# Values of a key step in two halves at two places, 256 queries a column tile

## What was changed

The values of a key step are taken in two halves of 1024 queries, each spread over all four column tiles with 256 queries a tile. In key step kt the second half of key step kt - 2 is done before j = 0, and the first half of kt - 1 before j = 2. In `o_ps` a column tile then holds other queries than before, so the store of a finished head uses two VectorE instructions in place of one.

```diff
+OQ = L // 2 // QC
...
-                nc.vector.tensor_tensor(o_sb[:].rearrange("p (q c) n -> p c q n", c=KT // QC)[:, :, :, bass.ds(slot * DH, DH)],
-                                        turned[:, :, 0:DH].rearrange("p (c q) d -> p c q d", q=QC),
-                                        rden[:]..., ALU.mult).then_inc(wide_read, 1)
+                tiles = o_sb[:].rearrange("p (h c t) n -> p h t c n", h=2, t=OQ // P)
+                for half in range(2):
+                    own = slice(half * KT // 2, (half + 1) * KT // 2)
+                    last = nc.vector.tensor_tensor(tiles[:, half, :, :, bass.ds(slot * DH, DH)],
+                                                   turned[:, own, 0:DH].rearrange("p (t c) d -> p t c d", c=QC),
+                                                   rden[:, own]..., ALU.mult)
+                last.then_inc(wide_read, 1)
...
-            def values(slot, u, kt):
+            def values(slot, u, kt, half):
-                if kt == 0:
+                if kt == half == 0:
...
-                pe.wait_ge(exp_done, slot * 2 * KT + 2 * kt + 2)
+                pe.wait_ge(exp_done, slot * 2 * KT + 2 * kt + half + 1)
                 for c in range(QC):
-                    last = nc.tensor.matmul(o_ps[VW * c:VW * (c + 1), :], vh[u][:, kt, :], probs[kt % P_BUFS][:, c * 512:(c + 1) * 512],
-                                            start=(kt == 0), stop=(kt == KT - 1), tile_position=(0, VW * c))
-                last.then_inc(pv_mm, 1)
+                    q = half * (L // 2) + c * OQ
+                    last = nc.tensor.matmul(o_ps[VW * c:VW * (c + 1), half * OQ:(half + 1) * OQ], vh[u][:, kt, :],
+                                            probs[kt % P_BUFS][:, q:q + OQ],
+                                            start=(kt == half == 0), stop=(kt == KT - 1 and half == 1), tile_position=(0, VW * c))
+                if half:
+                    last.then_inc(pv_mm, 1)
+
+            def values_behind(slot, u, kt, half):
+                if kt >= 0:
+                    values(slot, u, kt, half)
+                elif not known(slot, 0):
+                    values(slot - 1, (u - 1) % HEAD_BUFS, KT + kt, half)
...
                     for j in range(QC):
+                        if j == 0:
+                            values_behind(slot, u, kt - 2, 1)
+                        if j == 2:
+                            values_behind(slot, u, kt - 1, 0)
                         if searched(slot, kt):
...
                         scores(slot, u, kt, j)
-                    if kt:
-                        values(slot, u, kt - 1)
-                    elif not known(slot, 0):
-                        values(slot - 1, (u - 1) % HEAD_BUFS, KT - 1)
...
-            values(SLOTS - 1, HEAD_BUFS - 1, KT - 1)
+            values(SLOTS - 1, HEAD_BUFS - 1, KT - 2, 1)
+            values(SLOTS - 1, HEAD_BUFS - 1, KT - 1, 0)
+            values(SLOTS - 1, HEAD_BUFS - 1, KT - 1, 1)
```

More of the change, by code:

```diff
@@ L1196, in take_o @@
                 dve.wait_ge(rden_done, slot + 1)
-                nc.vector.tensor_tensor(o_sb[:].rearrange("p (q c) n -> p c q n", c=KT // QC)[:, :, :, bass.ds(slot * DH, DH)],
-                                        turned[:, :, 0:DH].rearrange("p (c q) d -> p c q d", q=QC),
-                                        rden[:].rearrange("p (c q) -> p c q", q=QC).unsqueeze(3).broadcast_to([P, KT // QC, QC, DH]),
-                                        ALU.mult).then_inc(wide_read, 1)
+                tiles = o_sb[:].rearrange("p (h c t) n -> p h t c n", h=2, t=OQ // P)
[3 more added lines that the diff above has]
+                                                   turned[:, own, 0:DH].rearrange("p (t c) d -> p t c d", c=QC),
+                                                   rden[:, own].rearrange("p (t c) -> p t c", c=QC).unsqueeze(3).broadcast_to(
+                                                       [P, OQ // P, QC, DH]), ALU.mult)
+                last.then_inc(wide_read, 1)
             def take_turned(use, k, c):
```

## The computation

```python
# x: (2, 2048, 256); 16 heads of 16; all float32
q, k, v = heads_of(layernorm(x) @ w_qkv + b_qkv)
w = softmax(rope(q) @ rope(k).T / 4)               # per (batch, head): 2048 x 2048
attn = merge_heads(w @ v) @ w_out + b_out
idx = argmax(layernorm(x) @ sign(tile_sigs).T)     # one of 8 experts for each token
out = x + attn + (layernorm(x) @ W[idx] + b)
```

## Baseline

| what | before |
|---|---|
| time, median of 3 (lowest to highest) | 1659.74 us (1658.8 to 1661.86) |
| the profiled execution: its time, its span | 1656.36 us, 1654.6 us |
| mean granted TensorE clock | 0.965 of full |
| TensorE matmul busy, whole span | 1471.4 us (89%) |
| VectorE busy, whole span | 1305.7 us (79%) |
| ScalarE busy, whole span | 1281.6 us (77%) |
| 600 to 900 us: TensorE, VectorE, ScalarE busy | 274.07, 244.75, 258.99 us of 300 |
| 600 to 900 us: granted clock | 0.99 |

### Profiler output for the unedited kernel

One profiled execution on the slowest core, in us unless ns is written; L12 is line 12 of the kernel. 1 busy time (PEld: TensorE's weight loads), 2 busy tenths in 40 slices (PEclk: granted clock), 3 DMA queues, 4 the chain that ended last, 5 costly groups with the idle time before them and its releaser, 6 DMA issues. The chain is left out here.

```text
span 1654.6 us, 32781 instructions
## 1 busy us (share of the span) xinstructions
PE 1471.4 (89%) x9207; PEld 455.2 (28%) x9207; DVE 1305.7 (79%) x2850; ACT 1281.6 (77%) x1606; POOL 333.6 (20%) x445
## 2 busy tenths in 40 slices
PE   6787898888999899998999899989998999998889
PEld 4444212222222222222222222222222222222217
DVE  6897798888888788887888788878887888887607
ACT  3333239999888888887888888888898888888985
POOL 5665206310011001100110011001110011001505
PEclk9898659999999999999999999999999999999999
DMA  6333400321012112211221122111120122110206
GB/s 218 114 118 108 129 1 2 79 49 38 23 43 54 32 39 55 55 39 40 55 55 39 41 55 55 39 40 42 44 53 23 30 53 55 26 32 25 86 1 204
DMA packets 67611, 94.60 MB, mean 57 GB/s; under 512 B 17990, under 2 KB 52438, under 8 KB 67171
## 3 DMA queue, kind: packets, MB, share of 16 engines
q1 hardware_dynamic: 52384, 59.01, 13.3%
q0 software_dynamic: 10512, 29.44, 6.5%
q10 hardware_dynamic: 4530, 3.90, 0.8%
HBM read 67.74 MB, written 24.15 MB: 56 GB/s over the span
## 5 line engine op out<-in xcount | busy, mean ns | idle before, releaser
L1120 ACT ACTIVATE probs<-st_ps 128x1024 f32<-128x1024 f32 x1024 | 999.1, 1027 | 59.3 <-PE st_ps L1357 58.9
L1147 DVE TENSOR_REDUCE chunk_max<-wide_ps 128x1 f32<-128x512 f32 x1276 | 821.4, 685 | 173.5 <-PE wide_ps L1344 162.4
L1357 PE MATMUL st_ps<-q_st,k_st 51*128 51x512 f16 x2048 | 668.5, 387 | 1.3 <-ACT probs L1120 0.2
L1371 PE MATMUL o_ps<-probs,vh 128*32 128x512 f32 x4096 | 550.9, 610 | 0.7 <-ACT probs L1120 0.7
L1344 PE MATMUL wide_ps<-k_st,q_st 48*128 48x512 f16 x1276 | 424.9, 392 | 51.9 <-DVE chunk_max L1147 32.9
L1344 PE MATMUL wide_ps<-f_st,q_st 48*128 48x512 f16 x768 | 306.0, 400 | 74.6 <-ACT apart_abs L1089 49.5
L1089 ACT ACTIVATE apart_abs<-wide_ps 128x512 f32<-128x512 f32 x384 | 230.3, 600 | 162.8 <-PE wide_ps L1344 133.6
L1153 DVE CUSTOM_DVE_ANT_0 fold_sum<-wide_ps,apart_abs 128x512 bf16<-128x512 f32 x384 | 262.1, 683 | 11.6 <-PE wide_ps L1344 8.6
L1027 POOL COPY vh<-v_sb 128x256 f32 (+1 forms) x32 | 12.5, 396 | 961.6 <-ACT o_acc L1106 958.5
L1344 PEld LDWEIGHTS wide_ps<-k_st,q_st 48*128 48x128 f16 x1276 | 110.1, 94 | 324.7 <-DVE chunk_max L1147 179.1
L1344 PEld LDWEIGHTS wide_ps<-f_st,q_st 48*128 48x128 f16 x768 | 71.3, 93 | 432.9 <-DVE chunk_max L1147 205.0
(11 more groups left out here) (146 smaller groups left out, 963.7 us busy)
## 6 DMA issues: line engine op xcount, KB each, us to landing
q_st<-qk_parts SPq DMA_DIRECT2D x192, 64.0 KB
k_st<-qk_parts SPq DMA_DIRECT2D x192, 64.0 KB
qk_parts<-parts SPq DMA_DIRECT2D x16, 512.0 KB, 2.9
ffn_sorted<-y_tile SPq DMA_DIRECT2D x40, 128.0 KB, 3.8
xn<-xn_sb SPq DMA_DIRECT2D x8, 512.0 KB, 3.6
xc_sb<-in_L_attn_x_dram SPq DMA_DIRECT2D x32, 128.0 KB, 2.6
out_dram<-y_sb SPq DMA_DIRECT2D x32, 128.0 KB, 2.4
x_sb<-in_L_attn_x_dram ACTq DMA_DIRECT2D x6, 512.0 KB, 3.5
```

The lines of the kernel that those rows point to most:

```text
L1120: nc.scalar.activation(probs[kt % P_BUFS][:, half * (L // 2):(half + 1) * (L // 2)], st_ps[half][:], ACT.Exp, scale=scale).then_inc(exp_do ...
L1147: nc.vector.tensor_reduce(maxima[:, qt, j:j + 1], wide_ps[k % WIDE][:], AX_X, ALU.max).then_inc(wide_read, 1)
L1357: mm = nc.tensor.matmul(st_ps[half][:, c * 512:(c + 1) * 512], k_st[u][HALF:HALF + RA, kt * P:(kt + 1) * P], q_st[u][HALF:HALF + RA, j * 5 ...
L1371: last = nc.tensor.matmul(o_ps[VW * c:VW * (c + 1), :], vh[u][:, kt, :], probs[kt % P_BUFS][:, c * 512:(c + 1) * 512], start=(kt == 0), st ...
```

## On the chip

The edit saved 3.0% of the run time.

| what | before | after |
|---|---|---|
| time, median (lowest to highest), measured together | 1660.8 us (1658.8 to 1661.92) | 1611.05 us (1607.98 to 1613.94) |
| the profiled execution's span | 1654.6 us | 1606.8 us |
| mean granted TensorE clock | 0.965 | 0.962 |
| regular key step (median of its kind) | 2.39 to 2.40, one in four 2.49 us | 2.21 us |
| key step with a feed-forward product | 3.45 us | 3.27 us |

The ratio is 0.9701, 95% interval [0.9676, 0.9727]: 49.7 us less. The last three rows of the table are read from the starts of the scores in the timelines: the length of a key step runs from its first scores matmul to that of the next; a regular one has no transpose, no feed-forward and no start or end of a head in it. The attention's key steps are 47 us shorter and the span is 48, so the gain is made in the key steps.

A forecast was written before the change was run, and what follows sets the result against it. No engine was taken as full; TensorE, ScalarE and VectorE hold one another up through search and score banks. Waits removed less blocks added gave 65 us over 512 key steps, halved to 28 us less: 1632 us, between 1580 and 1685.

The forecast's parts named there:

- The direction: Attention stage: splitting the 1.0 us piece in which TensorE gives the others nothing makes the kernel faster; chance 0.64 by over 0.2%.
- The price of the second block: TensorE in attention: 0.15 us to leave, 0.09 to enter, up to 0.24 a key step, 27 us of the 300.
- slack: TensorE in attention: has slack when the others are full, leaving 15 to 22 of the added 27 us.
- The gain from the waits: Attention, 600 to 900 us: two thirds of ScalarE's 38 us and some of VectorE's go, together 30 to 35 us.
- the net gain of a key step: Attention: about 0.13 us less a key step, 65 us over 512, halved for chained waits and TensorE becoming fullest: 28 us.
- The other side: Attention: TensorE full at 2.71 us, 0.06 us a key step lost, about 1690 us; slower by over 0.2%: chance 0.29.

## Looking back

### Why the prediction was right, and which term was too small

The main cause of the outcome: before, the whole values block (the matmuls of a key step's probabilities by the head's values), 1.00 us, lay inside a ring through the search banks, and the change leaves only half of it there. Four searches a key step share three banks, so the ring runs from a search through VectorE's read, the search that reuses the bank, and the block to the next search: 2.49 us a key step (2.40 where ScalarE reads), with TensorE's own work only 1.97 us. After, the ring is about 2.07 us (1.18 from a search to the one that reuses its bank, 0.89 to the next over half a block) and TensorE's own work, 2.21 us, sets the length of a regular key step. TensorE's idle time before the searches fell from 26.0 to 4.9 us in 300, and the time from 1660.8 to 1611.05 us. Two runs show that both parts are needed: the two halves left together at the old place took 1664.8 us, and the whole block moved to between j = 1 and j = 2, the second and the third of a key step's four pairs of a search and a scores matmul, took 1723.0 us, each against 1658.8 before.

- **The direction was right and for a related reason.** I said that TensorE's 1.0 us piece in which the others get nothing new is what costs, and that cutting it would give more than the second block takes. It did.
- **The price of the second block was right.** I put 0.15 us to leave a block and 0.09 to enter it, 0.24 us a key step. Measured were 0.23 with two blocks, and with four blocks the key step was 2.71 us, 0.25 more for each further one. I let slack hide 5 to 12 of the 27 us that this makes in 300; in the regular key steps, where TensorE is now full, it hides none. By the Trainium skill (TensorEngine Tiling (Array Packing), Key Properties) a change of the tiling mode drains TensorE; the trace agrees, since two halves that stand together without such a change last 1.00 us, as the whole block, and two halves apart 1.14.
- **The gain from the waits was named by the wrong rows.** I expected two thirds of ScalarE's 38 us of waits in 300 us to go, and some of VectorE's. ScalarE's went from 38.0 to 31.2, and VectorE's rose from 32.1 to 37.9. The time came back on TensorE, in the idle time before its searches' matmuls. I had read the 84.2 us for which searches wait for VectorE's maxima as slack to hide the second block. They are waits of weight loads, and they tell neither slack nor gain: they fell to 34.2 us with the change, but also to 46.9 with the halves together, where nothing was gained.
- **The term that was too small is the net gain of a key step.** I had 0.13 us, took half of it "because the waits are chained and TensorE becomes the fullest engine", and came to 28 us less over 512 key steps (half of the 65 us is 32.5; the 28 is a slip). Measured was 0.09 us on the average of all key steps, 49.7 us in all. Chained waits are a reason for the opposite of halving: in a ring, what is taken out of one member comes off the period in full, down to the next limit. A regular key step fell from 2.40 or 2.49 to TensorE's 1.97 + 0.24 = 2.21 us, by 0.18 to 0.28, more than even the 0.13. This could have been read from the timeline of before: three distances of 0.22, one of 0.31, one block of 1.00 and the price of the second. But 0.2 us times 512 would have been as wrong, some 108 us: eleven of a head's sixteen key steps gave 65 us, and the other five took 18 back, 9 in the one where VectorE's work for the next head's shift sets the length and some 6 at the turns of the loop. So the forecast lay in the right order of size also because one error, too little for a regular key step, was partly offset by another, the same gain for all of them.
- **The other side didn't happen, and I had its number from the wrong place.** I feared TensorE full at 2.47 + 0.24 = 2.71 us. The 2.47 was the mean busy time of all key steps, with feed-forward products and transposes in it and modelled ends, compared with a mean period of 2.70 that has them too. A regular key step had 1.97 us of work in 2.40 to 2.49.
- **Luck was in it.** I hadn't asked between which scores the second block stands. One place earlier, before j = 1, the kernel took 1730 to 1752 us; evenly spaced before j = 1 and j = 3 it took 1694.0: both slower than before. A block between the two scores that one exponential waits for delays that exponential, and a second ring, through a score bank, makes the regular key step 2.42 us or more, as long as before, so the gain is gone. That both became slower still comes from other key steps, and with the block before j = 1 in part from a lower granted clock; it wasn't taken apart. The prediction would have read the same for all three.

What holds the time now: TensorE has no idle time in regular key steps, and a further block shows in full. With the first halves' block left out, 0.66 us of TensorE's work a key step less, the kernel still took 1582.5 us, because ScalarE needs 1.81 us in one key step of four and 2.3 in three, some 2.2 on average. So a TensorE with 30% less work in a key step brought 29 us, at a granted clock of 0.928; at the clock of the other runs it might be somewhat more, which no run shows.

### What to carry to other kernels

Before summing busy times, write down each ring of buffers with its times from the timeline: fill, read, the fill that reuses the buffer, and whatever the filling engine does in between. The longest ring or the fullest engine sets the period, and a large block of other work on the filling engine belongs in two places if it lies in the ring, at a price for each entry (here 0.24 us). Put the pieces between buffers and not between two fills that one reader waits for: here that one step of place decided between 1611 us and 1730 or more. Then sum the irregular steps by themselves: here they took back 18 us of the 65 that the others gave. And read the gain from the idle time before an engine's matmuls, not from the waits of its weight loads.

### What the runs showed of the hardware

Leaving and entering the column-tiled block costs 0.15 and 0.09 us, whatever its length of 128, 256 or 512 queries a tile: the blocks took 0.36, 0.57 and 1.00 us, which is 0.15 and a quarter, a half or the whole of 0.85, and each began 0.31 or 0.32 us after the last pair, where pairs are 0.22 apart. The number of matmuls in it costs 0.01 us at most (16 records in 1.00 us, as 8).

Each turn of the loop over heads stops TensorE for microseconds with nothing to wait for. TensorE in the kernel after:

```profile
724.07 0.38 PE L1362 MATMUL st_ps<-q_st,k_st 51*128 51x512 f16 x1
728.13 1.08 PE L1377 MATMUL o_ps<-probs,vh 128*32 128x256 f32 x8 [3.68 <-issue]
729.14 0.60 PE L1349 MATMUL wide_ps<-f_st,q_st 48*128 48x512 f16 x1
```

And the granted clock behind that pause (columns as in the window above):

```profile
728.10:733.00 4.90, 4.87 (x32) 0.88 (x32) 1.94 (x3) 2.29 (x3) 0.00 (x0) 0.50 0.03 7
734.00:744.00 10.00, 9.70 (x102) 3.11 (x97) 8.70 (x19) 8.56 (x11) 3.52 (x6) 1.00 0.65 149
```

After 3.7 us without a matmul TensorE ran 4.9 us at the lower of its two clock levels (0.50 of full, 1.2 GHz; a search takes 0.60 us instead of 0.39), then at the higher. The five longest key steps, one a turn, are 5.0 to 5.6 us before, with pauses of 2.33 to 2.86, and 6.0 to 6.6 after, with pauses of 3.30 to 3.82. With the key step behind each that gives back some 1.4 us a turn, about 7 us of the gain. Why the pause is longer is open. The number of matmuls alone isn't it: with as many as in the change, the halves together at the old place, the pauses were 2.6 to 3.1 us, with half as many, the whole block moved, 3.0 to 3.3, and with the first halves' block left out 3.5 to 3.9.

A pause isn't the only thing before a lower clock: with the second block before j = 1, TensorE was busy 9.4 of the 10 us from 1630 us at a granted clock of 1.00, and then ran at 0.50 from 1650 to 1700 us, busy all the time. What brought that about is open.
